# Attention with three units of scores in PSUM, one bank for the weighted sums and one bank for every transpose and projection

**Profile.** How to read it: one execution, slowest core, us unless ns; L and a number is a source line. 1 busy time by engine, 2 the same in 40 slices (tenths; PEclk the granted TensorE clock), 3 DMA queues, 4 the chain that set the end, 5 groups by cost and what they waited for, 6 DMA issues and landing times. The chain is left out here.

```text
span 517.4 us, 10491 instructions
## 1 busy us (share of the span) xinstructions
PE 424.2 (82%) x3350; PEld 222.5 (43%) x3350; DVE 377.1 (73%) x809; ACT 345.4 (67%) x411; POOL 241.5 (47%) x243
## 2 busy tenths in 40 slices
PE   1799991489887941888999957999999999999994
PEld 0456661235525420544655533344444444344442
DVE  4988866488978760788887883867667767776774
ACT  2367860278767640657788747888878887888780
POOL 7631120017777778783000007754727563655670
PEclk9999996569979785888999987999999999999997
DMA  7555566804258885024363101083757374747001
GB/s 192 211 192 195 195 234 176 168 1 135 72 145 146 145 148 120 2 67 127 94 147 111 45 15 30 18 178 69 163 110 165 67 150 95 156 106 136 22 2 42
DMA packets 45599, 59.40 MB, mean 115 GB/s; under 512 B 9514, under 2 KB 37628, under 8 KB 44396
## 3 DMA queue, kind: packets, MB, share of 16 engines
q1 hardware_dynamic: 40316, 56.08, 44.4%
q0 software_dynamic: 4096, 2.62, 2.5%
q10 hardware_dynamic: 1152, 0.26, 0.3%
HBM read 44.00 MB, written 20.71 MB: 125 GB/s over the span
## 5 line engine op out<-in xcount | busy, mean ns | idle before, releaser
L1382 ACT ACTIVATE pb<-ps 128x1024 f32<-128x1024 f32 x160 | 155.3, 1025 | 30.4 <-PE ps L1504 30.4
L1038 ACT ACTIVATE cp<-pm 128x1024 bf16<-128x1024 f32 x112 | 111.1, 1022 | 64.1 <-PE pm L1100 55.6
L1417 DVE TENSOR_TENSOR pb<-pb,keep_min 128x512 f32<-128x512 f32 (+1 forms) x160 | 106.5, 677 | 57.3 <-ACT pb L1382 56.9
L1504 PE MATMUL ps<-qT,kT 74*128 74x384 bf16 (+3 forms) x512 | 95.1, 305 | 4.3 <-ACTq L1372 1.9
L807 POOL DMA_INDIRECT xg_d<-xn_all,idx x64 | 65.6, 1025 | 65.1 <-DVEq L995 45.9
L841 DVE TENSOR_REDUCE blkmax<-pm 128x8 f32<-128x1024 f32 x48 | 58.5, 1220 | 42.8 <-PE pm L1100 42.4
L1522 PE MATMUL po<-pb,v_s 128*32 128x512 f32 (+3 forms) x1024 | 88.5, 441 | 1.0 <-DVE pb L1417 0.7
L1348 POOL DMA_INDIRECT g<-y_d,idx_s x64 | 70.9, 1107 | 23.9 <-issue 17.1
L1091 PE MATMUL pm<-mk,mq 32*128 32x128 bf16 (+3 forms) x512 | 44.8, 323 | 34.0 <-PEq L257 16.1
L1504 PEld LDWEIGHTS ps<-qT,kT 74*128 74x128 bf16 x512 | 37.7, 98 | 76.0 <-ACT pb L1382 47.0
L1100 PE MATMUL pm<-hide,ident_bf 128*128 128x256 bf16 (+1 forms) x320 | 50.0, 271 | 0.0
(11 more groups left out here) (145 smaller groups left out, 585.6 us busy)
## 6 DMA issues: line engine op xcount, KB each, us to landing
qT<-qp_d SPq DMA_DIRECT2D x24, 384.0 KB
kT<-kp_d SPq DMA_DIRECT2D x24, 384.0 KB
mq<-qp_d SPq DMA_DIRECT2D x64, 64.0 KB
mk<-kp_d SPq DMA_DIRECT2D x64, 64.0 KB
w_s<-in_L_ffn_W_dram SPq DMA_DIRECT2D x16, 256.0 KB, 3.1
qp_d<-parts SPq DMA_DIRECT2D x8, 384.0 KB, 2.6
kp_d<-parts SPq DMA_DIRECT2D x8, 384.0 KB, 3.1
xT<-xnT_d SPq DMA_DIRECT2D x12, 256.0 KB, 3.7
```

Of the source, the lines that this page charges most:

```text
L1038: act.activation(cp[:, y % NCP, :, :], pm[:, bank:bank + 2, :].rearrange("p a (b c) -> p (a b) c", c=P), ACT.Copy).then_inc(b_cp, 1)
L1382: act.activation(pb[:, r, :], ps[:, s:s + 2, :].rearrange("p a c -> p (a c)"), ACT.Exp).then_inc(a_e, 1)
L1417: dve.tensor_tensor(v, v, m, ALU.min).then_inc(a_m, 1)
L1504: mm = pe.matmul(o, kT[0:SROWS, k % 2, h, kt * P:(kt + 1) * P], qT[0:SROWS, k % 2, h, 0:nq], start=(c0 % 512 == 0), stop=True, skip_group_ ...
```

**Timings so far.**

- median of 3 runs: 520.81 us (520.51 to 521.76)
- the profiled execution: 519.13 us, span 517.4 us
- mean granted clock of TensorE: 0.915
- PE busy: 424.2 us (82% of the span)
- DVE busy: 377.1 us (73%)
- ACT busy: 345.4 us (67%)

**Reference program.**

```python
# x: 8 x 512 x 128, float32; 16 heads of 8; 8 experts, top 2
def attention(xn):
    q = (xn @ Wq.T + bq).reshape(B, T, 16, 8)      # k and v in the same way
    scores = jnp.einsum('bqhd,bkhd->bhqk', q, k) * attn_scale[0]
    scores = jnp.where(mask[None, None], -jnp.inf, scores)   # mask by chunks of 64
    attn = jax.nn.softmax(scores, axis=-1)
    out = jnp.einsum('bhqk,bkhd->bqhd', attn, v).reshape(B, T, C)
    return out @ Wo.T + bo
...
xn = _layernorm(x)
return x + attention(xn) + mixture_of_experts(xn)
```

**Patch.**

- `ps` grows from 4 to 6 banks: scores wait for the exponential of the unit three back.
- `po` shrinks from two banks to one: the first weighted sum of a pair waits until the pair before has been copied out. `evacuate` stays where it is in VectorE's list, behind the masking of unit 3.
- `px` becomes another name of `pv`, with waits on TensorE that keep the users of that bank in order.
- The weighted sums of a group are issued in two pieces, behind units 0 and 2, and no longer in three, behind units 0, 2 and 4.
- The loops over pairs of batches of TensorE, VectorE and ScalarE are unrolled.

```diff
-        ps = banks("ps", 4, c2)
-        po = banks("po", 2, c2)
+        PSU = 3
+        ps = banks("ps", 2 * PSU, c2)
+        po = banks("po", 1, c2)
         pv = banks("pv", 1, c2)
-        px = banks("px", 1, c2)
+        px = pv
...
-                act.sem_inc(a_e, 2)
-                with act.Fori(0, B // 2) as i:
+                act.sem_inc(a_e, PSU)
+                for i in range(B // 2):
...
-                            s = 2 * (u % 2)
+                            s = 2 * (n % PSU)
...
-                    dve.wait_ge(a_e, un + 3)
+                    dve.wait_ge(a_e, PSU + un + 1)
...
-                    dve.tensor_copy(o_raw[:, r, :], po[:, r, :]).then_inc(a_oc, 1)
+                    dve.tensor_copy(o_raw[:, r, :], po[:, 0, :]).then_inc(a_oc, 1)
...
-                with dve.Fori(0, B // 2 - 1) as i:
+                for i in range(B // 2 - 1):
...
                     pe.wait_ge(a_res, 2 * i + k + 1)          # project_v
+                    if 2 * i + k == 1:
+                        pe.wait_ge(a_oq, 2)
...
-                    s = 2 * ((g * NU + u) % 2)
+                    s = 2 * (((2 * i + k) * UB + g * NU + u) % PSU)
...
                         if half == 0:                         # weighted
-                            pe.wait_ge(a_oc, pp + 1)
+                            pe.wait_ge(a_oc, pp + 2)
...
-                                mm = pe.matmul(po[W * a:W * (a + 1), r, 0:nq],
+                                mm = pe.matmul(po[W * a:W * (a + 1), 0, 0:nq],
...
                     pe.wait_ge(a_oq, pp + 1)                  # transposes
+                    n = 2 * i + k
+                    if r == 1 and n == B - 1:
+                        pe.wait_ge(a_res, n + 2)
+                    elif r == 1:
+                        pe.wait_ge(a_vc, n + 2)
+                    elif n == 0:
+                        pe.wait_ge(a_vc, 1)
+                    else:
+                        pe.wait_ge(a_otc, n + 1)
...
                     pe.wait_ge(a_otc, 2 * i + k + 2)          # project_out
+                    if 2 * i + k < B - 1:
+                        pe.wait_ge(a_oq, NPR * (2 * i + k + 1) + 2)
...
-                            for kt in {0: (3,), 2: (2,), 4: (0, 1)}.get(u, ()):
+                            for kt in {0: (3,), 2: (2, 0, 1)}.get(u, ()):
                                 weighted(*before, kt)
...
-                with pe.Fori(0, B // 2 - 1) as i:
+                for i in range(B // 2 - 1):
```

**Effect.** New time over old: 1.0575, so slower.

| | before | after |
|---|---|---|
| median | 520.66 us (519.54 to 521.76, 4 runs) | 550.16 us (548.83 to 553.31, 4 runs) |
| ratio after to before | | 1.0575, 95% interval 1.0521 to 1.0629 |
| the profiled execution | 519.13 us | 551.18 us, span 549.2 us |
| mean granted clock of TensorE | 0.915 | 0.900 |

A forecast was written before the change was run, and what follows sets the result against it. TensorE was taken to set the attention's pace: 24 us of waits for the copy plus 3 at the values' projection minus 8 gained is +19 us, taken as 17, giving 538 us, range 524 to 550.

The forecast's parts named there:

- The main cause: First weighted sum of a pair waits for the previous pair's copy behind unit 3's masking: 1.35 to 1.8 us, 15 times, 24 us.
- took off 2 us: Total slowdown taken as 17 us instead of 19, since copies out of po may come a little earlier than reckoned.
- The projection of the values waits more: It loses the 0.79 us piece of sums ahead of it: up to 0.8 us in 7 batches, 3 us real.
- should cost little: The shared transposes bank was expected to cost little; no term in the sum.
- the 8 us that it took off: Gain in the attention: 3 us from fewer switches, 3 us from hidden waits, about 2 us at the unrolled loops.
- one switch less between scores and sums: On TensorE in the attention: estimated gain of 0.1 us in each of 32 groups, 3 us.
- hidden waits: In the attention: another 3 us gained from waits that become hidden.
- The 2 us at the unrolled loops: Gain of about 2 us at the attention's unrolled loops, taken from a 1.9 us wait in the profile.
- a third unit of scores gives a lead that TensorE doesn't need: In the attention TensorE sets the pace and hardly waits, so a third unit takes away waits that are hardly there.
- The rival of the forecast: Late exponentials hide in TensorE's busy time; three units free 22 us, copy costs 12: about 511 us; faster, chance 0.09.

**Why the prediction was right in its direction and too small in its size.**

- **The main cause, forecast rightly.** The kernel became slower because the weighted sums of a pair, with one bank, wait for the copy of the pair before, which VectorE issues only behind the masking of unit 3. The forecast was 15 waits of 1.35 to 1.8 us, 24 us. Measured were 15 waits, 1.18 or about 1.62 us as a rule, 2.2 and 2.7 once each, 23.4 us. With the copy moved ahead of that masking, and nothing else changed, the kernel took 519.07 us where the changed one takes 550.16. The forecast took off 2 us because copies might come earlier than reckoned; they did not. The wait itself can't be left out: the Trainium skill, "PSUM — Partial Sum Buffer", section "PSUM bank collisions raise a hardware error", has it that two engines must not touch a bank's same quadrant at once and that semaphores have to guard it; no run here tried that. What was free was the copy's place in the list.

- **The projection of the values waits more, forecast rightly.** 3 us were allowed for it, because the piece of sums ahead of it moves forward; the waits went from 1.4 to 4.8 us. The reason holds too: with only unrolled loops they were 1.8 us, with the sums in two pieces besides 5.1. The output projection added 1.6 us of waits for the normalised heads, part of the shared bank, for which the forecast had put nothing because it "should cost little". All of TensorE's waits in the attention add up to 33.3 us against 7.3 before, 26.0 more, and its idle time grew by 25.9.

- **The step that failed: the sum let a stall cost only its own length and had no term for TensorE's clock, so the 8 us that it took off did not show in the time.** They were to come from one switch less between scores and sums, hidden waits and unrolled loops. The work did get shorter, 23.8 to 22.9 us a batch at a granted clock of 1.00, about 8 us in all by that figure. But TensorE's busy time in the attention rose by 2.5 us. The difference, some 10.5 us, is an estimate of what the clock took. In three of the eight batches of the changed kernel the granted clock is 0.94, because part of each runs at 1.2 instead of 2.4 GHz, and the same matmuls take 24.6 us; the first batch fell from 0.94 to 0.82. Before, batches two to seven were all at 1.00. Each of the five stretches at half the clock, with 22.4 us of busy time in them, begins around the end of a wait for the copy of 1.6 us or more. The Trainium skill, "TensorE: Matmul & The Clock Gate", section "What's actually happening", says that the gate halves the rate by how busy the engine has been of late; this trace agrees as far as the places go, but not each such wait is followed by a fall: four of about the same length were not. With the copy moved forward, batches two to seven were all at 1.00 again (the last at 0.86, against 0.91 with the late copy and 0.92 before). TensorE was idle 19.7 us less and busy 8.4 us less with the same matmuls, and the kernel gained 31 us. The same six batches were at 1.00 in the four other kernels in which the sums did not wait for the late copy; in the one other kernel in which they did, with two units of scores, the seventh was at 0.89. These are one trace of each kernel, and no run changed the clock by itself.

- **What the 8 us were made of was right only in part.** The 2 us at the unrolled loops were read from a wait of 1.9 us that belongs to no turn of a loop: it comes once, before the first scores of the attention at 312 us, and it is still 1.9 us with the loops unrolled and in the changed kernel. Unrolled loops alone took 518.32 us, ratio 0.9957 (0.9906 to 1.0009), so a gain of about this size isn't shown. The work of a batch was 23.8 us before, about 23.5 with the loops unrolled, 23.2 with two pieces besides, and 22.9 with the third unit. That the parts come to some 8 us is in part luck.

- **A second step that was wrong, though it hardly moved this time: "a third unit of scores gives a lead that TensorE doesn't need".** It was read from the order of the kernel before, where sums of 1.0, 0.78 and 0.79 us lie between the scores and 30.4 us of ScalarE's idle time cost nothing. The same change packs two of these pieces into one of 1.43 us. The kernel before with only that and unrolled loops took 530.84 us against 521.11 us, with 14.1 us in which the scores wait for an exponential; with unrolled loops alone it took 518.32 us against 521.57. With three units and the copy in time that wait is gone (0.2 us). Had the copy been issued in time, taking the third unit away would have cost some 18 us (519.07 to 537.28 us). Beside the late copy it is worth nothing measurable (550.16 against 551.45 us), since TensorE, held up either way, stands longer at the one wait when the other is taken away: 13.2 us at the scores and 12.3 at the sums with two units, 23.4 at the sums alone with three.

- **The rival of the forecast, faster because late exponentials hold up weight loads unseen, did not come true.** What it supposed was not there to gain: the kernel with three units and the copy in time took 519.07 us, 0.9931 (0.9886 to 0.9977) of before, and its attention lasted as long as before's (203.7 against 203.3 us). What its shorter work saved went into idle time, 17.3 us against 11.1, with 3.7 us of new waits for the values in it.

- **What stays open.** Why five of the nine waits of 1.6 us or more have a fall of the clock beside them and four have none is not shown, and the size of the loss, some 10.5 us, is from one trace. Part of it may be chance: the first batch was also at 0.83 in the kernel of before with two pieces and unrolled loops, and at 0.67 in the one with the early copy and two units, in neither of which the sums waited for the copy. What the shared bank costs is not separated either: the kernel with two units and two banks for the sums took 530.84 us (525.39 to 536.07) without it and 533.86 us (530.37 to 535.06) with it. Three units with the sums still in three pieces were not tried.

**What to carry to other kernels.**

When a double buffer is given up, look at where its emptying stands in the other engine's list: the copy has to be issued as soon as the last sum that it needs is done, not behind work for a later unit. One line moved was worth 31 us here. A chain of parts (larger pieces, one more buffer, a bank less) should be costed as the new order and not against the old one: in the old order the scores waited only 1.4 us for exponentials, in the new one the third unit was needed, and the stall hid that. Idle time on the engine that sets the pace costs its own length and, in this trace, some of the clock beside it, so a sum of stalls alone can come out too low: 25.9 us more idle time here, 29.5 us more in all although the work got shorter.

**What the runs showed of the hardware.**

- The granted clock fell in the midst of an attention whose batches kept TensorE busy for over 80% of their time. The waits beside which it fell were 1.6 to 2.7 us long. In three batches with 3.8 to 3.9 us of idle time it was 0.94, which made 22.9 us of matmuls 24.6; three batches with 3.4 to 4.5 us of idle time kept 1.00.
- The length of one wait doesn't decide it. With two pieces, unrolled loops and otherwise the banks of before, batches two to seven had 14.7 us of waits, none over 1.2 us, and stayed at 1.00. With one bank for the sums and two units of scores the clock fell at 483.1 us, right behind waits of 0.68 and 0.77 us with 0.6 us of work between them.
- A stall for a semaphore can be filed under "issue": 14 of the 15 waits for the copy were, and only the copy's end 0.1 us before the sum's start, on VectorE's own row, told whose they were.
